# An attention and channel-norm kernel: f and g of the second image, the scaled values of the first, and the order of its first tiles are moved

### What does this kernel compute?

```
# x: (8, 128, 32, 32); N = 1024 positions; f and g have 16 channels, h has 128
x_f, x_g, x_h = Wf x + bf, Wg x + bg, Wh x + bh          # per image
beta = softmax(x_f^T x_g, axis=-1)                       # 1024 x 1024 per image
y = x + gamma * (x_h @ beta)
# then over y:
x_n = y / max(norm of y per image and channel, 1e-12)
cos = sum over images and positions of x_n x_n^T / B     # 128 x 128
idx = top_k(-|cos|^T, 4)                                 # the partners of each channel
mean, var = moments of y over a channel and its partners, per image
out = gamma * (y - mean) * rsqrt(var + 1e-5) + beta
```

### What was edited?

- TensorE makes both halves of f and g of the second image after the scores of tiles 0 and 1 and before those of tile 2 (before: after the scores of tile 2 and, for the second half, between attended tiles 0 and 1). After its wait for the values of the first image it does five dummy products into o_ps.
- The values of the first image's eight tiles are scaled by ScalarE (`first_values`, a semaphore of its own), no longer by VectorE.
- VectorE makes the second half of fg_parts of image 0 ahead of the first row maximum; the parts of image 1 and the order of maxima and bias additions are moved.
- Tiles are scored in another order against the attended ones (`SCORED_FIRST`).
- Tile 0 of the second image is a whole tile (`WHOLE_SECOND`) and no longer a split one.

```diff
--- before.py
+++ after.py
@@ -55,7 +55,9 @@
 WHOLE_LATER = (1, 4)
 WHOLE_LAST = (1, 3, 5, 6)
 
-SCORED_FIRST = (3, 5, 6, 7, 9, 10, 11, 12)
+SCORED_FIRST = (3, 4, 5, 7, 8, 9, 11, 12)
+RAMP = 8
+WHOLE_SECOND = (0, 1, 4)
 
 
 def build(nc, x, wide, out):
@@ -69,6 +71,8 @@
     assert C == P and H == 2 and T == 8 and B >= 3
 
     def is_split(n):
+        if T <= n < 2 * T:
+            return n % T not in WHOLE_SECOND
         return n % T not in (WHOLE_FIRST if n < T else WHOLE_LATER if n < T * L else WHOLE_LAST)
 
     SPLIT_TILES = [n for n in range(TILES) if is_split(n)]
@@ -79,18 +83,18 @@
 
 
     def scored_by(n):
-        return SCORED_FIRST[max(n, 0)] if n < T else min(n + AHEAD + 1, TILES)
+        return SCORED_FIRST[max(n, 0)] if n < RAMP else min(n + AHEAD + 1, TILES)
 
     def handled(n, lag):
 
-        if n < T:
+        if n < RAMP:
             return range(scored_by(n - 1), scored_by(n))
-        return range(scored_by(max(n - 1 - lag, T - 1)), scored_by(max(n - lag, T - 1)))
+        return range(scored_by(max(n - 1 - lag, RAMP - 1)), scored_by(max(n - lag, RAMP - 1)))
 
     def due(n, first, later):
 
         def through(k):
-            return min(k + (first if k < T else later) + 1, TILES)
+            return min(k + (first if k < RAMP else later) + 1, TILES)
         return range(through(n - 1), through(n))
 
     with ExitStack() as ctx:
@@ -182,6 +186,7 @@
         low_ready = sem("low_ready")
         vh_ready = sem("vh_ready")
         vl_ready = sem("vl_ready")
+        vn_first = sem("vn_first")
         vn_ready = sem("vn_ready")
         first_half = sem("first_half")
         attended = sem("attended")
@@ -287,7 +292,7 @@
 
             def low_values(n):
                 t = n % T
-                pool.wait_ge(vn_ready, n + 1)
+                pool.wait_ge(vn_ready, n - T + 1)
                 pool.wait_ge(vh_ready, split_at[n] + 1)
                 nc.gpsimd.tensor_tensor(v_low[t][:, :], vnorm[t][:, :], v_high[t][:, :].bitcast(F32),
                                         ALU.subtract).then_inc(vl_ready, 1)
@@ -350,30 +355,39 @@
                 nc.scalar.activation(v_high[t][:, :], values[b % 2][:, t, :], ACT.Copy,
                                      scale=rinv[:, t:t + 1]).then_inc(vh_ready, 1)
 
+            def first_values(n):
+                act.wait_ge(rinv_ready, n + 1)
+                act.wait_ge(v_ready, n // TH + 1)
+                nc.scalar.activation(vnorm[n][:, :], values[0][:, n, :], ACT.Copy,
+                                     scale=rinv[:, n:n + 1]).then_inc(vn_first, 1)
+
             act.wait_ge(wfg_in, 16)
             act.wait_ge(bias_ready, 1)
             for h in range(H):
                 negate_high(0, h)
-            for n in range(SCORED_FIRST[0]):
-                exp(n)
+            exp(0)
+            negate_high(1, 0)
+            exp(1)
+            first_values(0)
+            exp(2)
+            first_values(1)
+            negate_high(1, 1)
             for b in range(B):
                 for t in range(T):
                     slot = T * b + t
                     for n in handled(slot, 1):
                         exp(n)
-                        if b == 0 and is_split(n):
+                        if slot < RAMP and is_split(n):
                             high_part(n)
-                    if b > 0:
+                    if slot >= RAMP:
                         for n in handled(slot, 2):
                             if is_split(n):
                                 high_part(n)
                     for n in due(slot, 2, 2):
-                        if is_split(n):
+                        if n < T:
+                            first_values(n)
+                        elif is_split(n):
                             high_values(n)
-                    if b == 0 and t == 0:
-                        negate_high(1, 0)
-                    if b == 0 and t == 1:
-                        negate_high(1, 1)
                     if t == 7 and b + 2 < B:
                         negate_high(b + 2, 0)
                     if t == 0 and 0 < b < L:
@@ -421,8 +435,7 @@
                 b, t = divmod(n, T)
                 dve.wait_ge(rinv_ready, n + 1)
                 dve.wait_ge(v_ready, H * b + t // TH + 1)
-                if b > 0:
-                    dve.wait_ge(attended, n - T + 1)
+                dve.wait_ge(attended, n - T + 1)
                 nc.vector.tensor_scalar(vnorm[t][:, :], values[b % 2][:, t, :], rinv[:, t:t + 1], 0.0,
                                         ALU.mult, ALU.add, accum_out=v_sums[:, t:t + 1]).then_inc(vn_ready, 1)
 
@@ -472,22 +485,20 @@
             dve.wait_ge(wfg_in, 16)
             nc.vector.tensor_tensor(low_bias[:, :], wd[:, BFG:BFG + 1], wd[:, NMASK:NMASK + 1],
                                     ALU.mult).then_inc(bias_ready, 1)
-            for h in range(H):
-                dve.wait_ge(neg_ready, h + 1)
-                parts(g_rows[0][f_rows, halves[h]], g_part_rows, h, g_head)
-                if h == 0:
-                    make_parts(0, 0)
+            dve.wait_ge(neg_ready, 1)
+            parts(g_rows[0][f_rows, halves[0]], g_part_rows, 0, g_head)
+            make_parts(0, 0)
+            dve.wait_ge(neg_ready, 2)
+            parts(g_rows[0][f_rows, halves[1]], g_part_rows, 1, g_head)
             dve.wait_ge(const_in, 16)
+            make_parts(0, 1)
+            row_max(0)
             add_value_bias(0, 0, o_ps)
-            row_max(0)
+            row_max(1)
             add_value_bias(0, 1, o_ps)
-            row_max(1)
             invert_sum(0)
-            make_parts(0, 1)
             row_max(2)
-            scale_values(0)
             invert_sum(1)
-            scale_values(1)
             nc.vector.tensor_copy(ident_b[:, :], ident).then_inc(ident_ready, 1)
             for b in range(B):
                 for t in range(T):
@@ -496,10 +507,8 @@
                         dve.wait_ge(attended, T * b)
                         for h in range(H):
                             residual(b - 1, h)
-                    if t == 1 and b < L:
+                    if t == 1 and 0 < b < L:
                         make_parts(b + 1, 0)
-                    if t == 2 and b == 0:
-                        make_parts(1, 1)
                     if t in (2, 3) and 0 < b < L:
                         add_value_bias(b + 1, t - 2, w_ps)
                     if t in (3, 4) and b == 0:
@@ -514,12 +523,15 @@
                         add_gram(b - 1, w_ps[:, BANK:BANK + P])
                     for n in handled(slot, 0):
                         row_max(n)
+                    if b == 0 and t in (1, 2):
+                        make_parts(1, t - 1)
                     if t == 1 and 0 < b < L:
                         make_parts(b + 1, 1)
                     for n in due(slot, 2, 3):
                         invert_sum(n)
                     for n in due(slot, 2, 2):
-                        scale_values(n)
+                        if n >= T:
+                            scale_values(n)
 
             for h in range(H):
                 if h == 0:
@@ -608,8 +620,8 @@
 
         @block.tensor
         def _(pe):
-            def keep_warm(to):
-                for _ in range(WARM_UPS):
+            def keep_warm(to, count=WARM_UPS):
+                for _ in range(count):
                     nc.tensor.matmul(to[:, halves[0]], warm[:, 0:P], warm[:, :], start=True, stop=True)
 
             def project_fg(b, h):
@@ -645,7 +657,10 @@
                     high, low = probs_high[i % PARTS], probs_low[i % PARTS]
                     products = [(v_high[t], high), (v_low[t], high), (v_high[t], low)]
                 else:
-                    pe.wait_ge(vn_ready, n + 1)
+                    if b == 0:
+                        pe.wait_ge(vn_first, n + 1)
+                    else:
+                        pe.wait_ge(vn_ready, n - T + 1)
                     products = [(vnorm[t], probs[n % PROBS])]
                 for h in range(H):
                     if t == 0 and b > 0:
@@ -713,16 +728,20 @@
                 project_values(0, o_ps, h)
             pe.wait_ge(zeros_set, 2)
             pe.wait_ge(g_head, H)
-            for n in range(SCORED_FIRST[0]):
-                score(n)
+            score(0)
+            score(1)
+            next_fg(1, 0)
+            next_fg(1, 1)
+            score(2)
+
+
             pe.wait_ge(v_ready, H)
+            keep_warm(o_ps, 5)
             for b in range(B):
                 for t in range(T):
                     slot = T * b + t
                     for n in handled(slot, 0):
                         score(n)
-                    if b == 0 and t < 2:
-                        next_fg(1, t)
                     if t == 7 and b + 2 < B:
                         next_fg(b + 2, 0)
                     if t == 0 and 0 < b < L:
```

### Where does the old version spend its time?

How to read it: one execution, slowest core, us unless ns; L and a number is a source line. 1 busy time by engine, 2 the same in 40 slices (tenths; PEclk the granted TensorE clock), 3 DMA queues, 4 the chain that set the end, 5 groups by cost and what they waited for, 6 DMA issues and landing times.

```text
span 203.9 us, 2738 instructions
## 1 busy us (share of the span) xinstructions
PE 181.0 (89%) x783; PEld 125.2 (61%) x783; DVE 157.3 (77%) x394; ACT 154.5 (76%) x253; POOL 122.5 (60%) x106
## 2 busy tenths in 40 slices
PE   7859999999999999999999999999999989994000
PEld 3525645478667867686768676877777765753000
DVE  1598797786889778986998698869886997466650
ACT  2344658997999899989999999999999988720420
POOL 4000004655997799679967997799787985621400
PEclk9978999999999999999999999999999999999655
DMA  5981100020001100110002000200020000000298
GB/s 196 346 345 26 26 3 2 0 46 7 0 0 29 26 0 0 27 29 3 0 6 45 3 0 0 51 2 3 2 51 0 0 3 0 0 0 2 86 402 335
DMA packets 4014, 10.72 MB, mean 53 GB/s; under 512 B 544, under 2 KB 672, under 8 KB 4000
## 3 DMA queue, kind: packets, MB, share of 16 engines
q1 hardware_dynamic: 3424, 9.18, 13.4%
q10 hardware_dynamic: 576, 1.38, 1.8%
HBM read 4.52 MB, written 4.19 MB: 43 GB/s over the span
## 4 chain that ended last, share of the span: by engine, by line
PE 76%; DVE 8%; issue 6%; ACT 4%; POOL 1%; DVEq 0%; ACTq 0%; POOLq 0%
PE o_ps L654 41%; PE s_ps L635 13%; PE w_ps L616 6%; PE w_ps L621 6%; PE w_ps L669 3%; PE w_ps L663 3%; DVE nmax L411 2%; ACT probs L332 2%; PE o_ps L613 2%; DVE xy L606 2%; ACT probs_high L341 1%; PE o_ps L751 1%; DVE g_rows L431 1%; POOL v_low L292 1%; PE s_ps L663 1%
## 5 line engine op out<-in xcount | busy, mean ns | idle before, releaser
L270 POOL TENSOR_TENSOR probs_low<-probs,probs_high 128x1024 fp32r<-128x1024 f32 x40 | 95.7, 2392 | 56.5 <-ACT probs_high L341 56.5
L332 ACT ACTIVATE probs<-s_ps,nmax 128x1024 f32<-128x1024 f32 x64 | 71.1, 1111 | 21.2 <-DVE nmax L411 21.1
L411 DVE TENSOR_REDUCE nmax<-s_ps 128x1 f32<-128x1024 f32 x64 | 77.8, 1217 | 9.8 <-PE s_ps L635 9.5
L635 PE MATMUL s_ps<-g_rows,fg_parts 128*128 128x512 f32 x128 | 47.4, 454 | 3.1 <-ACT probs L332 2.3
L654 PE MATMUL o_ps<-probs,vnorm 128*128 128x512 f32 x96 | 45.5, 596 | 0.0
L341 ACT ACTIVATE probs_high<-probs 128x1024 fp32r<-128x1024 f32 x40 | 42.1, 1052 | 0.1
L654 PE MATMUL o_ps<-probs_high,v_high 128*128 128x512 f32 x80 | 35.0, 437 | 1.1 <-POOL v_low L292 1.1
L654 PE MATMUL o_ps<-probs_low,v_high 128*128 128x512 f32 x80 | 31.4, 392 | 0.0
L654 PE MATMUL o_ps<-probs_high,v_low 128*128 128x512 f32 x80 | 31.3, 392 | 0.0
L635 PEld LDWEIGHTS s_ps<-g_rows,fg_parts 128*128 128x128 f32 x128 | 21.7, 192 | 12.5 <-issue 6.1
L654 PEld LDWEIGHTS o_ps<-probs,vnorm 128*128 128x128 f32 x96 | 18.2, 191 | 15.7 <-issue 12.5
(11 more groups left out here) (86 smaller groups left out, 171.2 us busy)
## 6 DMA issues: line engine op xcount, KB each, us to landing
xy<-x_dram SPq DMA_DIRECT2D x7, 512.0 KB, 5.3
out_dram<-xy SPq DMA_DIRECT2D x5, 512.0 KB, 5.8
g_rows<-fg_parts SPq DMA_DIRECT2D x14, 128.0 KB, 2.2
out_dram<-xy ACTq DMA_DIRECT2D x2, 512.0 KB, 4.1
xy<-x_dram SPq DMA_DIRECT2D x2, 256.0 KB, 3.7
out_dram<-xy SPq DMA_DIRECT2D x2, 256.0 KB, 2.2
wd<-wide_dram ACTq DMA_DIRECT2D x1, 256.0 KB, 4.3
wd<-wide_dram ACTq DMA_DIRECT2D x1, 66.5 KB, 3.5
```

The source lines that it names most:

```text
L270: nc.gpsimd.tensor_tensor(probs_low[i % PARTS][:, :], probs[n % PROBS][:, :], probs_high[i % PARTS][:, :].bitcast(F32), ALU.subtract).then ...
L332: nc.scalar.activation(probs[n % PROBS][:, :], s_ps[n % 2][:, :], ACT.Exp, bias=nmax[:, n % T:n % T + 1], accum_out=rsum[:, n % T:n % T + ...
L411: nc.vector.reduce_max(nmax[:, n % T:n % T + 1], s_ps[n % 2][:, :], AX_X, negate=True).then_inc(max_ready, 1)
L635: last = nc.tensor.matmul(s_ps[n % 2][:, h], fg_parts[b % 2][:, t * P:(t + 1) * P], g_rows[b % 2][:, h], start=True, stop=True)
```

### How long did it take before?

| what | us |
|---|---|
| time, median of 3 runs | 205.92 (205.45 to 206.01) |
| the profiled execution, its time | 205.75 |
| its span in the profile | 203.9 |
| TensorE busy (matmul) | 181.0 (89%) |
| VectorE busy | 157.3 (77%) |
| ScalarE busy | 154.5 (76%) |
| GpSimd busy | 122.5 (60%) |

### What was expected?

TensorE was taken to bound the kernel nearly everywhere, so only a shorter ramp could pay. Terms: -0.86 - 0.5 - 1.26 + 0.33 = -2.3 us, 0.3 given back for new waits: 203.9 us, range 202.7 to 205.5.

### What happened to the run time?

The edit saved 1.1% of the run time.

| | before | changed |
|---|---|---|
| time, us | 206.19 median of 6 (205.45 to 206.76) | 203.50 median of 6 (203.12 to 203.92) |
| ratio to before | 1 | 0.9889, 95% interval 0.9855 to 0.9923 |
| span of the profiled execution, us | 203.9 | 201.3 |

What follows compares the result with a forecast made beforehand.

Steps and rivals of the forecast that it cites:

- new waits: Ramp: scores wait on ScalarE, whose exponentials now share it with negations and scalings; 0.3 us given back.
- The clock: Ramp, from attended tile 0's start at 15.77 us: full clock instead of 0.73 gives back about 0.5 us.
- That step: Attended tile 0 starts about when it did (15.77 us), as its softmax chain keeps its length.
- The product moved out from between two tiles: Second image's second-half f and g product moves into the gap before the first attended tile; saves 0.86 us.
- The unsplit tile 8: Second image's tile 0: the 1.26 us wait for its values' low part goes; TensorE takes 0.33 us more.
- The scalings moved to ScalarE: Ramp: VectorE loses eight scalings; ScalarE takes them in idle time and is not slower there; no separate gain.
- The new order: Ramp: no separate term for the order; 0.3 us given back for new waits of scores on ScalarE.
- The way to the other side: Ramp: clock falls anyway, dummies take 0.45 us each, the 1.26 wait moves to tile 10; about 206.8 us; slower 0.10.

### Why the total was right and its terms were not

The forecast was 203.9 us; the changed kernel took 203.50, against 206.19 before. The main cause of the 1.1% is that TensorE's first idle gap, 2.10 us behind the first two tiles' scores, is filled with the f and g products of the second image. With these put back where they had been, and the five dummy products left out, but with the new order, ScalarE's scalings and the unsplit tile kept, the kernel took 206.25 us, a ratio of 1.0013 (0.9986 to 1.0040) to the kernel before: no gain. With the gap then filled by the same products as throwaway work, it took 204.62 us, 0.9945 (0.9922 to 0.9968). The whole change gives 0.9889 (0.9855 to 0.9923).

In steps, from the first scores to the first value product of the third image: 34.21 us before; 34.13 with everything but the filled gap; 32.65 with the gap filled by throwaway work, so that the clock holds; 32.04 with the real products in it and the dummies behind it. So 0.08, 1.48 and 0.61, together 2.17 us. The prediction's sum was 2.3, less 0.3 for new waits.

- **The clock**, predicted at 0.5 us, was worth 1.48 in these steps: the term that was most mis-sized. The prediction counted slow work only from the start of the first attended tile (15.77 us), and said that this tile would start about when it did, since its softmax chain keeps its length. That step failed. The clock had been at 0.5 from 12.94 us, and the scores of tile 2 (1.22 us instead of 0.73) and an f and g product (1.91 instead of 1.02) lay slow ahead of that tile. And the chain did not keep its length: VectorE had scaled the tile's values behind a third row maximum, until 15.72 us, 5.99 us after the first scores; ScalarE was done 5.26 us after them. With the scalings on ScalarE, holding the clock brought the tile's start from 6.21 to 5.31 us after the first scores, 0.90 of the 1.48 us; the other 0.58 came behind its start, near the 0.5 that were predicted for that part. In the kernel before, the slow product and VectorE's scaling ended together, just ahead of the tile, so a full clock alone would have brought less there. An estimate from the traces is 0.4 to 0.6 us: from the tile's start to the next scores it took 1.70 us instead of 1.31, and with VectorE's scalings and the clock held the tile started at 5.80 instead of 6.04. No run held the clock in the kernel before.
- **The product moved out from between two tiles**, predicted at 0.86, went with 0.61: right in kind, a little less than its length.
- **The unsplit tile 8**, predicted at a wait of 1.26 less 0.33, so 0.93, gave 0.68: with it split again alone, that stretch was 0.68 us longer and the time 204.17 us. The size was nearer than the reasoning. The 1.26 us were idle time of weight loads; the matmul rows show only 0.44 us in which TensorE itself was idle there. The rest came by another way: the high part of that tile on ScalarE delays the exponentials of the next.
- **The scalings moved to ScalarE** were taken as free and given no price. Put back on VectorE alone, they cost 1.27 us of the stretch (205.14 us): they stand behind a row maximum of 1.21 us, so the first attended tile starts at 5.80 instead of 5.45, and later scores wait for exponentials.
- **The new order** had been given a cost, 0.3 us of new waits. With the old order put back alone the stretch is 0.56 us longer (204.56 us), so it is a gain here.
- **The way to the other side**, the clock falling all the same and dummies of 0.45 us each, did not come: the granted clock was 1.00 and the five took 1.25 us together.

By the intervals of the time ratio the filled gap as a whole (1.0013 against 0.9889), the clock in it (1.0013 against 0.9945) and the scalings (0.9964, 0.9933 to 0.9995, against 0.9889) are clear of noise. For the product (0.9945), tile 8 (0.9919) and the order (0.9941) the interval overlaps or just touches that of the changed kernel, so these three sizes rest on one profiled execution of each kernel. Where the clock fell in other executions of the kernel before is not on record either: 48 of them took 204.23 to 206.77 us.

The single parts, each put back alone, add up to 4.6 us (1.48 + 0.61 + 0.68 + 0.56 + 1.27), but the change gained 2.17. They aren't independent: the order, the scalings and the unsplit tile save much once the gap is filled, and together only 0.08 us while it isn't. Part of the reason can be read in the kernel before. Ahead of its first attended tile a slow product and VectorE's scaling ended about together, and taking one away leaves the other. Behind that tile the matmul rows show only 0.19 and 0.44 us of idle time of TensorE up to the value product, which leaves little for the order and the unsplit tile to save. The rest was not taken further apart, and VectorE's new places of parts, maxima and bias additions were not put back by themselves.

That the total came out right is in part luck. Beside the measured steps the clock was put 0.98 us too low, the product 0.25 too high, and all else (0.93 for tile 8 less 0.3 for new waits, against 0.08) 0.55 too high, and these nearly cancel.

### What carries over to other kernels?

Where a granted clock below full speed stands behind an idle gap, price everything that runs slowly from the fall on, and follow it into what waits for it, not only the stage that is being looked at. Look at what else ends just ahead of a start: where two waits end together, as the slow product and the scaling did here, removing one gains little until the other is gone too. Take the idle time of TensorE from matmul rows, not from weight loads, which may wait while a matmul runs (1.26 us against 0.44 here). Work that has to be done anyway and has its data early is a better filler for such a gap than throwaway work (32.04 against 32.65 us here), and terms of a ramp shouldn't be added up as if each were worth the same without the others.

### What did the runs show of the hardware that had not been expected?

- Without the dummy products, the clock fell at 15.3 us although TensorE had been busy again since 14.60; it had idled for 1.41 us before that, less than the 2.10 us of the kernel before. A fall can come after the gap, on top of the work behind it.
- In the first 5 us the records give a granted clock of 1.00, but the matmuls don't bear it out: the eight dummies at the start took 3.52 us, 0.44 each, and the five behind the gap 1.25, 0.25 each. The Trainium skill, "TensorE: Matmul & The Clock Gate", Part 1, "Wait — 56ns, not 53.3ns?", gives 426.7 ns from one 512-column product to the next at 1.2 GHz and 215.7 ns at 2.4; the trace agrees with the lower clock for the first eight.
- The first image's f and g products took from 2.03 us (changed kernel) to 3.16 (f and g put back) in kernels that are the same up to there. The first scores began from 8.86 to 9.84 us. Such a difference of up to 1 us in the head of a single profile, which the programs don't explain, has to be taken out before two profiles are compared.
